# A gated linear-attention and feed-forward block: ScalarE's order, the order of the last stage, and the first tile block by block

## The chip, the cores and the metric

The kernel runs on one core of one Trainium2 chip. The metric is the time of one execution on the device in microseconds (us), lower is better. Engines are named as in the profile: PE is TensorE (matmul), PEld its weight loads, DVE is VectorE, ACT is ScalarE, POOL is GpSimd, SP is SyncE, which issues the transfers.

## The reference

The input `x` has 2048 tokens of 512 features, the only batch. It is normalised over the features to `xn`, and two branches are taken from it:

```
q  = k = elu(xn @ Wqk + bqk)        16 heads of 32
v  = silu(xn @ Wv + bv)
u  = silu(xn @ Wu + bu)
kv = k^T v  per head;   o = q @ kv;   o = layernorm(o) * ln_g + ln_b
s  = (u * o) @ Wo + bo
f  = (silu(xn @ w_gate^T) * (xn @ w_up^T)) @ w_down^T     hidden size 2048
out = x + s * silu(f)
```

All data are float32.

## The kernel before

**Precision.** Each float32 operand of a large product is split into a rounded part (`hi`, type fp32r) and the rest (`lo`); `product` (lines 1156 to 1160) adds three matmuls, hi by hi, hi by lo and lo by hi. ScalarE makes the `hi` parts, VectorE those `lo` parts that belong to activations, and POOL the `lo` parts of weights.

**Tiles and passes.** The tokens go in four tiles of 512, in blocks of 128 tokens. Two passes (`p` = 0, 1) each take two tiles. A pass first makes V (`project_v`, 12 matmuls per block of tokens), then runs 20 *groups* of weights: two for K, two for U, and for each of `c` = 0 to 7 one for the gate and one for the up projection. A group is a product of a 2 by 2 block matrix of weights with a 2 by 2 block matrix of tokens, with seven block products in place of eight (Strassen and Winograd); so POOL makes four sums of weights per group (`weight_sums`), and sums of tokens are made once per pass (`token_sums`, `t_his`, `t_los`).

**One group** (`run_group`, line 1219) issues seven products of six matmuls each, in four PSUM banks A to D. Product 0 goes to bank A. ScalarE copies bank A to `p1` (`snapshot`, line 630), because product 4 is added to the same bank; product 4 waits for that copy. VectorE adds `u2 = B + p1` and `u3 = D + u2` (lines 907 to 918); product 5 waits for `u3`. The four result blocks are `c11`, `c22`, `c21` and `c12`; `c12` comes last. The order on TensorE in a pass, from `c` = 1 on, is: gate group c, `project_down` of c - 1 (48 matmuls, which uses `h` = silu(gate) * up), and the up group c. In pass 0 the transposes of tiles 2 and 3 stand after `project_down` at `c` = 4 and 6 (`transpose_x`). In pass 1 the attention of one tile is spread over the `c`: at odd c `attend` and the statistics of its output, then `z_apply`; at even c its transposes (`transpose_z`).

**Order on the other engines.** Each engine runs its own list, written out by hand, and waits for semaphores. ScalarE's list in the loop over `c` (lines 773 to 802) is: roundings of the up weights (`weight_his(up(p, c))`, four), `snapshot(gate(p, c))`, the three silus and one copy of the gate (`gate_silus`), roundings of the next gate's weights, `x_copy` (tiles 2 and 3), `down_his`, `snapshot(up)`, roundings of `h` (`h_his`), and at c = 3 and 5 of pass 0 the normalisation of tile 2 or 3 (`x_normals`). VectorE's list in the loop stands in lines 1104 to 1134: `u_sums`, the gate's blocks, eight `f_add`, statistics where they are due, `u_sums` and the blocks of up with the `lo` parts of `h`, then `x_shift` or `z_apply`. POOL makes, in the same order as the groups, sums and `lo` parts of weights (`weights`), the `lo` parts of the down weights, and `power`, which turns variance into 1 / standard deviation. SP loads the raw weights of a group into one of two slots as soon as POOL has split the group before in that slot.

**Statistics** (`ln_stats_of`, line 811). Four `bn_stats`, one per block, give means and squared deviations of even and odd elements; seven operations on 128 x 4 numbers make the mean and the variance from them; POOL takes the power; for tile 0 VectorE normalises the blocks (line 883), for the other tiles ScalarE does so with a shift that VectorE makes (`x_shift`, `x_normals`).

**Start.** SP loads tile 0 of x (four blocks), Wv (two halves), bv, tile 1, and the constants. TensorE multiplies an identity to warm up (20 products), transposes tile 0, warms up again (9 products), and makes V; the transposes of tile 1 stand before the last V block of tile 0.

**Last stage.** After the last up group come `project_out(0)`, the last `project_down`, `transpose_z(3)` and `project_out(1)` to `(3)`. `project_out(0)` first waits for all four results of the last group (lines 1313 to 1317), since it uses their banks, and then for the parts of Wo and `y`. VectorE does eight `f_add`, with one `s_take(0, n)` after each of the first four, then `y_los(1)`, which `project_out(1)` waits for (lines 1135 to 1149).

Of the kernel before, what the change touches and what calls it, by code (L numbers as in the profile page):

```python
# [12 lines left out]
P = 128  # L13
TILE = 512
EPS = 1e-5
# [17 lines left out]
def build(nc, x, xT, w_in, w_down, w_v, w_o, bqk, bu, bo, ln_g, ln_b, bv, outT):  # L33
# [13 lines left out]
    with ctx:  # L47
# [6 lines left out]
        def scratch(name, shape):  # L54
# [32 lines left out]
        mean, mean_sum, mean_dif, dev_sum, var_in, var_out = (  # L87
            sb(name, [P, NB]) for name in ("mean", "mean_sum", "mean_dif", "dev_sum", "var_in", "var_out"))
# [27 lines left out]
        ident_ready = sem("ident_ready")  # L116
        half_ready = sem("half_ready")
        ln_stats = sem("ln_stats")
        ln_halves = sem("ln_halves")
        ln_terms = sem("ln_terms")  # L120
        ln_veps = sem("ln_veps")
# [157 lines left out]
        def _(sp):  # L279
            def load_x(i):  # L280
# [4 lines left out]
            def load_wv(p):  # L285
                r = v_ring(p)
                for n in range(2):
                    if p == 1:
                        sp.wait_ge(w_split, parts(r - 2 + n, 4))
                    sp.dma_start(raw_slot(r + n), w_v[:, 2 * n:2 * n + 2, :]).then_inc(w_loaded[(r + n) % 2], 16)  # L290
# [30 lines left out]
            load_x(0)  # L321
            load_wv(0)
# [9 lines left out]
            for p in range(2):  # L332
# [12 lines left out]
                for c in range(NCP):  # L345
# [3 lines left out]
                    elif p == 0:  # L349
                        load_wv(1)  # L350
# [67 lines left out]
        def _(pool):  # L418
            def power(n):
                pool.wait_ge(ln_veps, n + 1)  # L420
                pool.tensor_tensor(rstd[:, :], veps[:, :], half[:, :], ALU.pow).then_inc(ln_rstd, 1)
# [30 lines left out]
            def wv_los(p):  # L452
                for n, (k, part) in enumerate(V_PIECES[p]):
# [24 lines left out]
            power(0)  # L478
            wv_los(0)
# [39 lines left out]
        def _(act):  # L519
# [69 lines left out]
            def x_parts(i):  # L589
                for b in range(NB):  # L590
# [150 lines left out]
            for p in range(2):  # L741
# [678 lines left out]
```

## Time and profile before

| | us |
|---|---|
| median of 3 runs (lowest to highest) | 746.15 (745.36 to 748.05) |
| the profiled execution | 746.37 |
| its span, first to last instruction | 744.4 |
| TensorE busy | 715.2 |
| VectorE busy | 448.5 |
| POOL busy | 398.0 |
| ScalarE busy | 318.3 |
| mean granted clock of TensorE | 0.990 of full speed |

The profile is one execution. A row of a timeline gives the start, the time it took, engine, source line, operation, output and inputs, and how many were merged; in brackets stands how long the engine had been idle before and what released it. Matmuls overlap: one of 128 x 512 is shown with 0.39 us, but the next starts 0.227 us after it, so distances between starts are read, not durations. A releaser is inferred from semaphores.

### The profile page before, as it was taken

What the parts mean: (1) busy time and instruction counts of PE and PEld (TensorE: products, weight loads), DVE (VectorE), ACT (ScalarE), POOL (GpSimd) and SP (SyncE); (2) the same over time, 40 slices, a digit from 0 to 9 for tenths busy, and PEclk for the clock granted to TensorE, in tenths of its full rate; (3) what the DMA queues carried; (4) which work ended last, traced back from release to release, by engine and by line L of the source; (5) the groups of instructions that cost most, each with busy time, mean ns of one, the idle gap of its engine ahead of it and who ended that gap; (6) DMA issues with size and microseconds to landing.
All of it is one profiled execution on the core that took longest, in us unless ns stands there. A gap on an engine that the chain in (4) does not pass through costs nothing.

```text
span 744.4 us, 9417 instructions
## 1 busy us (share of the span) xinstructions
PE 715.2 (96%) x3338; PEld 590.3 (79%) x3338; DVE 448.5 (60%) x692; ACT 318.3 (43%) x560; POOL 398.0 (53%) x397
## 2 busy tenths in 40 slices
PE   7999999999979989998999999999999999999997
PEld 6887887887868777886888887877878787887786
DVE  6576245646745574558655355757575666758663
ACT  4678534334152343444378533334233514433240
POOL 4569586465553636429258576455655556324241
PEclk9999999999999998999999999999999999999999
DMA  6104420402101010103045350106210610432673
GB/s 223 46 32 172 165 85 29 169 29 86 57 28 57 29 57 29 57 29 98 1 170 201 111 197 29 57 30 195 108 37 24 231 57 29 141 114 97 245 281 114
DMA packets 21901, 73.49 MB, mean 99 GB/s; under 512 B 2784, under 2 KB 2784, under 8 KB 18912
## 3 DMA queue, kind: packets, MB, share of 16 engines
q1 hardware_dynamic: 21856, 72.89, 27.7%
q8 instruction: 28, 0.46, 0.2%
q14 instruction: 17, 0.14, 0.1%
HBM read 55.06 MB, written 17.83 MB: 98 GB/s over the span
## 4 chain that ended last, share of the span: by engine, by line
PE 73%; DVE 12%; ACT 7%; issue 3%; POOL 3%; DMA 1%; SPq 0%; DVEq 0%; ACTq 0%; POOLq 0%
PE bank L1158 23%; PE bank L1160 22%; PE bank L1159 22%; DVE hb L992 3%; DVE hb L935 2%; PE bank L1298 2%; PE bank L1259 2%; DVE h_lo L996 1%; DVE rb L833 1%; POOL wop_lo L455 1%; PE bank L1250 1%; ACT wop_hi L541 1%; ACT wop_hi L550 1%; ACT wop_hi L544 1%; ACT p L635 1%
## 5 line engine op out<-in xcount | busy, mean ns | idle before, releaser
L444 POOL TENSOR_TENSOR wop_lo<-raw,wop_hi 128x512 fp32r<-128x512 f32 x80 | 82.7, 1033 | 156.9 <-ACT wop_hi L541 152.4
L1158 PE MATMUL bank<-xt_hi,wop_hi 128*128 128x512 f32 x352 | 139.1, 395 | 5.1 <-DVE u L918 3.8
L1159 PE MATMUL bank<-xt_lo,wop_hi 128*128 128x512 f32 x352 | 138.0, 392 | 0.0
L1160 PE MATMUL bank<-xt_hi,wop_lo 128*128 128x512 f32 x352 | 137.8, 391 | 0.0
L1051 DVE TENSOR_TENSOR f<-f,bank 128x512 f32<-128x512 f32 x112 | 77.0, 687 | 75.8 <-PE bank L1160 75.7
L1158 PE MATMUL bank<-xb_hi,wop_hi 128*128 128x512 f32 x272 | 109.8, 404 | 13.3 <-ACT p L635 10.3
L1160 PE MATMUL bank<-xb_hi,wop_lo 128*128 128x512 f32 x272 | 106.8, 393 | 0.0
L1159 PE MATMUL bank<-xb_lo,wop_hi 128*128 128x512 f32 x272 | 106.7, 392 | 0.0
L444 POOL TENSOR_TENSOR wop_lo<-wsum,wop_hi 128x512 fp32r<-128x512 f32 x80 | 101.5, 1290 | 0.0
L1160 PE MATMUL bank<-h_hi,wd_lo 128*128 128x512 f32 x256 | 99.6, 389 | 0.0
L1159 PE MATMUL bank<-h_lo,wd_hi 128*128 128x512 f32 x256 | 99.6, 389 | 0.0
L1158 PE MATMUL bank<-h_hi,wd_hi 128*128 128x512 f32 x256 | 99.6, 389 | 0.0
L705 ACT ACTIVATE h_hi<-hb 128x512 fp32r<-128x512 f32 x64 | 38.9, 632 | 120.4 <-DVE hb L992 120.4
L461 POOL TENSOR_TENSOR wd_lo<-raw_down,wd_hi 128x512 fp32r<-128x512 f32 x32 | 41.4, 1316 | 84.8 <-ACT wd_hi L574 84.8
L1158 PEld LDWEIGHTS bank<-xt_hi,wop_hi 128*128 128x128 f32 x352 | 66.6, 189 | 22.9 <-DVE u L918 7.8
L1160 PEld LDWEIGHTS bank<-xt_hi,wop_lo 128*128 128x128 f32 x352 | 66.6, 189 | 14.2
L1159 PEld LDWEIGHTS bank<-xt_lo,wop_hi 128*128 128x128 f32 x352 | 66.7, 189 | 13.3
L1158 PEld LDWEIGHTS bank<-xb_hi,wop_hi 128*128 128x128 f32 x272 | 51.5, 189 | 29.9 <-ACT p L635 16.2
L913 DVE TENSOR_TENSOR u<-bank,p 128x512 f32<-128x512 f32 x40 | 27.6, 690 | 67.4 <-PE bank L1160 35.7
L935 DVE TENSOR_TENSOR g<-bank,u 128x512 f32<-128x512 f32 x54 | 37.3, 692 | 41.1 <-PE bank L1160 40.7
L1160 PEld LDWEIGHTS bank<-xb_hi,wop_lo 128*128 128x128 f32 x272 | 51.4, 189 | 11.1
L1159 PEld LDWEIGHTS bank<-xb_lo,wop_hi 128*128 128x128 f32 x272 | 51.6, 190 | 9.7
(118 smaller groups left out, 1186.6 us busy)
## 6 DMA issues: line engine op xcount, KB each, us to landing
raw<-in_w_in SPq DMA_DIRECT2D x40, 512.0 KB, 3.8
raw_down<-in_w_down SPq DMA_DIRECT2D x16, 512.0 KB, 3.4
q_dram<-rb SPq DMA_DIRECT2D x4, 1024.0 KB, 4.9
ra<-q_dram SPq DMA_DIRECT2D x4, 1024.0 KB, 7.2
ra<-u_dram SPq DMA_DIRECT2D x4, 1024.0 KB, 4.9
y_dram<-ra SPq DMA_DIRECT2D x3, 1024.0 KB, 9.3
f<-in_x SPq DMA_DIRECT2D x8, 256.0 KB, 6.1
raw<-in_w_v SPq DMA_DIRECT2D x4, 512.0 KB, 5.2
```

The lines of the kernel that those rows point to most:

```text
L444: pool.tensor_tensor(wop(wop_lo, gamma, op, ops), src, f32(wop(wop_hi, gamma, op, ops)), ALU.subtract)\
L461: pool.tensor_tensor(wd_lo[:, u, :], raw_down[:, u, :], f32(wd_hi[:, u, :]), ALU.subtract)\
L705: act.activation(h_hi[:, i, :], hb[:, i, :], ACT.Copy).then_inc(h_rounded, 1)
L913: dve.tensor_tensor(u2[:, :], bank[BB][:, :], p1[:, :], ALU.add).then_inc(u2_done, 1)
L935: return dve.tensor_tensor(dst, bank[psum][:, :], u[:, :], ALU.add)
L992: dve.tensor_tensor(hb[:, i, :], hb[:, i, :], g[:, i, :], ALU.mult).then_inc(h_done, 1)
L1051: dve.tensor_tensor(f[:, n, :], f[:, n, :], source, ALU.add).then_inc(f_added, 1)
L1158: pe.matmul(out, w[0], a[0], start=first, stop=False, skip_group_check=onto)
L1159: pe.matmul(out, w[0], a[1], start=False, stop=False, skip_group_check=onto)
L1160: return pe.matmul(out, w[1], a[0], start=False, stop=last, skip_group_check=onto)
L1259: last = pe.matmul(bank[kv_bank(t)][:, m * P:(m + 1) * P], knat_home(t)[:, b, m * P:(m + 1) * P], v_home(t)[:, b, m * P:(m + 1) * P], star ...
L1298: last = pe.matmul(bank[4 + b][:, m * P:(m + 1) * P], half_of(ra, 0)[:, m, b * P:(b + 1) * P], kvblk[:, m, :], start=True, stop=True)
```

## The change

- ScalarE: in the loop over `c`, `snapshot(gate)` stands ahead of the roundings of the up weights; `x_normals` of tiles 2 and 3 moves from the end of c = 3 and 5 to a place behind `gate_silus` of c = 4 and 6. At the start the roundings of Wv are interleaved with tile 0, and tile 1 comes ahead of the roundings of the first group and of V's silus.
- Statistics: `bn_aggr` (one per block) and one addition take the place of the seven small operations, everywhere.
- Tile 0: statistics, power and normalisation go block by block; the halves of Wv are loaded between the blocks of x; POOL's splits of Wv stand between the powers; TensorE makes V of a block between the transposes of the later ones. The second warm-up comes after the first block's transposes.
- Last stage: `project_out(0)` waits for each bank by itself, in the order A, B, D, C; one block of `y_los(1)` follows each of the last four `f_add`.

The diff, cut to its core (`x_normal_block` is the line 883 for one block; `x_shift`, `z_apply` and `x_scale_of` differ only in counts and in reading `moments`):

```diff
@@ semaphores and buffers @@
-        mean, mean_sum, mean_dif, dev_sum, var_in, var_out = (
-            sb(name, [P, NB]) for name in ("mean", "mean_sum", "mean_dif", "dev_sum", "var_in", "var_out"))
+        moments = sb("moments", [P, NB, 2])
...
@@ SyncE @@
-            load_x(0)
-            load_wv(0)
+            load_x(0, range(0, 1))
+            load_half_wv(0, 0)
+            load_x(0, range(1, 2))
+            load_half_wv(0, 1)
+            load_x(0, range(2, NB))
             load_bv()
             load_x(1)
...
@@ GpSimd @@
-            def power(n):
-                pool.wait_ge(ln_veps, n + 1)
-                pool.tensor_tensor(rstd[:, :], veps[:, :], half[:, :], ALU.pow).then_inc(ln_rstd, 1)
+            def power(n, blocks=slice(0, NB)):
+
+                pool.wait_ge(ln_veps, NB * n + blocks.stop)
+                pool.tensor_tensor(rstd[:, blocks], veps[:, blocks], half[:, blocks], ALU.pow)\
+                    .then_inc(ln_rstd, blocks.stop - blocks.start)
...
-            power(0)
-            wv_los(0)
+            power(0, slice(0, 1))
+            wv_los(0, range(0, 1))
+            power(0, slice(1, 2))
+            wv_los(0, range(1, 3))
+            power(0, slice(2, 3))
+            power(0, slice(3, 4))
+            wv_los(0, range(3, 5))
             power(1)
...
@@ ScalarE @@
-            wv_his(0)
-            x_parts(0)
+            wv_his(0, range(0, 2))
+            x_parts(0, range(0, 1))
+            wv_his(0, range(2, 5))
+            x_parts(0, range(1, NB))
             x_normals(1)
+            x_parts(1)
             weight_his(group(0, K0), range(0, 3))
-            v_silus(0, range(0, 2))
-            x_parts(1)
-            v_silus(0, range(2, NB))
+            v_silus(0, range(0, NB))
             t_his(0)
...
+                    snapshot(gate(p, c))
                     weight_his(up(p, c))
-                    snapshot(gate(p, c))
                     gate_silus(gate(p, c))
+                    if p == 0 and c in (4, 6):
+                        x_normals(c // 2)
...
                     h_his(C, up(p, c))
-                    if p == 0 and c in (3, 5):
-                        x_normals(2 + c // 4)
@@ VectorE @@
+            def ln_block(b, source):
+
+                dve.bn_stats(stats[:, b, :], source).then_inc(ln_stats, 1)
+
+            def ln_moments_of(n, b):
+
+                dve.wait_ge(ln_stats, NB * n + b + 1)
+                dve.bn_aggr(moments[:, b, :], stats[:, b, :]).then_inc(ln_moments, 1)
+
+            def ln_veps_of(n, blocks):
+                dve.wait_ge(ln_moments, NB * n + blocks.stop)
+                dve.tensor_scalar(veps[:, blocks], moments[:, blocks, 1], EPS, None, ALU.add)\
+                   .then_inc(ln_veps, blocks.stop - blocks.start)
...
+            def x_moments(i, b):
+                dve.wait_ge(x_loaded[i][b], 16)
+                if i == 1:
+                    dve.wait_ge(x_normal, NB)
+                ln_block(b, nat(i)[:, b, :])
+                ln_moments_of(i, b)
+                ln_veps_of(i, slice(b, b + 1))
...
-            x_stats(0)
-            dve.wait_ge(ln_rstd, 1)
-            for b in range(NB):
-                dve.tensor_scalar(nat(0)[:, b, :], nat(0)[:, b, :], mean[:, b:b + 1], rstd[:, b:b + 1],
-                                  ALU.subtract, ALU.mult).then_inc(x_normal, 1)
-            x_los(0, range(0, 2))
-            dve.wait_ge(x_normal, NB)
-            x_stats(1)
+            x_moments(0, 0)
+            x_normal_block(0)
+            x_moments(0, 1)
+            x_los(0, range(0, 1))
+            x_normal_block(1)
+            x_moments(0, 2)
+            x_moments(0, 3)
+            x_normal_block(2)
+            x_los(0, range(1, 2))
+            x_normal_block(3)
+            x_moments(1, 0)
+            x_moments(1, 1)
             x_los(0, range(2, 3))
-            x_shift(1)
+            x_moments(1, 2)
+            x_moments(1, 3)
             x_los(0, range(3, NB))
+            x_shift(1, slice(0, NB))
...
                 f_add(2 * NCP - 1, n)
                 if n < NK:
                     s_take(0, n)
-            y_los(1)
+                else:
+                    y_los(1, range(n - NK, n - NK + 1))
             y_products(NT - 1)
...
@@ TensorE @@
             keep_warm(WARM_UP)
-            transpose_x(0)
-            keep_warm(WARM_UP_X)
...
-                if t == 0:
-                    pe.wait_ge(c11_done, LAST + 1)
-                    pe.wait_ge(u2_done, LAST + 1)
-                    pe.wait_ge(c21_done, LAST + 1)
-                    pe.wait_ge(c12_done, LAST + 1)
-                elif t == 1:
+                if t == 1:
                     pe.wait_ge(s_taken, NK)
...
-                        for m in range(NK):
+                        for m, done in ((BA, c11_done), (BB, u2_done), (BD, c21_done), (BC, c12_done)):
+                            if k == 0:
+                                pe.wait_ge(done, LAST + 1)
                             last = product(bank[s_bank(t, m)][:, :], wo[k][m], y[k], k == 0, k == NK - 1)
...
+            transpose_x(0, range(0, 1))
+            keep_warm(WARM_UP_X)
+            transpose_x(0, range(1, 2))
+            project_v(0, 0)
+            transpose_x(0, range(2, 3))
+            project_v(0, 1)
+            transpose_x(0, range(3, NB))
+            project_v(0, 2)
+            transpose_x(1, range(0, 2))
+            project_v(0, 3)
+            transpose_x(1, range(2, NB))
+            for b in range(NB):
+                project_v(1, b)
             for p in range(2):
-                for i in (2 * p, 2 * p + 1):
-                    for b in range(NB):
-                        if i == 0 and b == NB - 1:
-                            transpose_x(1)
-                        project_v(i, b)
                 if p == 1:
+                    for i in (2, 3):
+                        for b in range(NB):
+                            project_v(i, b)
```

## Rows read from the trace of the kernel before

**Rows 1.** The page, busy time (share of the span) and instructions of each engine

```profile
PE 715.2 (96%) x3338; PEld 590.3 (79%) x3338; DVE 448.5 (60%) x692; ACT 318.3 (43%) x560; POOL 398.0 (53%) x397
```

**Rows 2.** Waits of TensorE over the span: us in total, times, longest us

```profile
PE bank L1158 <- ACT p L635: 10.3, 14, 4.0
...
PE bank L1158 <- DVE u L918: 3.8, 4, 1.1
...
PE bank L1158 <- DVE xb_lo L1066: 1.5, 1, 1.5
...
PE bank L1158 <- POOL wop_lo L509: 1.2, 1, 1.2
```

**Rows 3.** Timeline of TensorE, two stretches: start, us, engine, line, operation [idle before]

```profile
208.38 0.39 PE L1160 MATMUL bank<-xt_hi,wop_lo 128*128 128x512 f32 x1
212.72 0.50 PE L1158 MATMUL bank<-xb_hi,wop_hi 128*128 128x512 f32 x1 [3.96 <-ACT p L635]
...
217.39 0.40 PE L1159 MATMUL bank<-xb_lo,wop_hi 128*128 128x512 f32 x1
...
276.44 0.39 PE L1160 MATMUL bank<-xt_hi,wop_lo 128*128 128x512 f32 x1
280.78 0.80 PE L1158 MATMUL bank<-xb_hi,wop_hi 128*128 128x512 f32 x1 [3.96 <-ACT p L635]
...
285.64 0.41 PE L1160 MATMUL bank<-xt_hi,wop_lo 128*128 128x512 f32 x1
```

**Rows 4.** Windows: busy time (instructions) by engine, granted clock, DMA share, GB/s

```profile
214.00:218.00 4.00, 4.00 (x12) 3.09 (x11) 1.50 (x3) 1.18 (x3) 3.78 (x6) 0.58 0.34 119
```

**Rows 5.** Timeline of ScalarE, pass 0, around c = 4

```profile
207.40 2.93 ACT L579 ACTIVATE rb<-rb,shift,rstd 128x512 f32<-128x512 f32 x4 [0.83 <-DVE shift L844]
...
212.10 0.57 ACT L635 ACTIVATE p<-bank 128x512 f32<-128x512 f32 x1
```

**Rows 6.** Timeline of TensorE, pass 0, c = 5, from before the wait to after it

```profile
245.94 0.39 PE L1160 MATMUL bank<-xt_hi,wop_lo 128*128 128x512 f32 x1
...
249.47 0.39 PE L1158 MATMUL bank<-xb_hi,wop_hi 128*128 128x512 f32 x1
```

**Rows 7.** Timeline of VectorE, pass 0, c = 5

```profile
243.37 1.47 DVE L996 TENSOR_TENSOR h_lo<-hb,h_hi 128x512 fp32r<-128x512 f32 x2
```

**Rows 8.** Timeline of VectorE, pass 1, c = 2

```profile
482.23 2.96 DVE L833 TENSOR_SCALAR rb<-bank,mean,rstd 128x512 f32<-128x512 f32 x4
...
485.82 0.69 DVE L918 TENSOR_TENSOR u<-bank,u 128x512 f32<-128x512 f32 x1
```

**Rows 9.** Timelines of VectorE and POOL, last stage

```profile
680.95 0.69 DVE L935 TENSOR_TENSOR hb<-bank,u 128x512 f32<-128x512 f32 x1
...
704.85 2.49 DVE L1066 TENSOR_TENSOR xb_lo<-raw,xb_hi 128x512 fp32r<-128x512 f32 x4
...
674.07 3.80 POOL L509 TENSOR_TENSOR wop_lo<-raw,wop_hi 128x512 fp32r<-128x512 f32 x3
```

**Rows 10.** Timeline of TensorE, start of the kernel

```profile
1.55 6.73 PE L1165 MATMUL bank<-ident 128*128 128x128 f32 x40 [1.55 <-POOL ident L475]
...
26.09 1.91 PE L1176 MATMUL bank<-ident,f 128*128 128x128 f32 x16
...
41.95 0.39 PE L1158 MATMUL bank<-xb_hi,wop_hi 128*128 128x512 f32 x1
...
59.85 0.50 PE L1158 MATMUL bank<-xt_hi,wop_hi 128*128 128x512 f32 x1 [1.11 <-DVE u L918]
```

**Rows 11.** Timelines of VectorE and POOL, start of the kernel

```profile
3.56 1.32 DVE L814 BATCH_NORM_STATS2 stats<-f 128x6 f32<-128x512 f32 x2 [2.16 <-DMA f<-in_x]
...
7.56 0.17 DVE L818 TENSOR_TENSOR mean_sum<-stats 128x4 f32<-128x4 f32 x1
...
8.57 1.03 POOL L421 TENSOR_TENSOR rstd<-veps,half 128x4 f32<-128x4 f32 x1 [7.07 <-DVE veps L828]
```

**Rows 12.** Line 883, the four normalisations of tile 0: ns min/median/max

```profile
L883 DVE TENSOR_SCALAR f<-f,mean,rstd x4: 949/1484/1490, 9.6 to 13.9; 128x512 f32<-128x512 f32 x4
```

More of the change, by code:

```diff
@@ L279, in _, with load_half_wv, load_x, load_wv_again @@
         def _(sp):
-            def load_x(i):
-                for b in range(NB):
+            def load_half_wv(r, n):
+                sp.dma_start(raw_slot(r + n), w_v[:, 2 * n:2 * n + 2, :]).then_inc(w_loaded[(r + n) % 2], 16)
+            def load_x(i, blocks=range(NB)):
+                for b in blocks:
                     sp.dma_start(nat(i)[:, b, :], x[i * TILE + b * P:i * TILE + (b + 1) * P, :])\
                       .then_inc(x_loaded[i % 2][b], 16)
-            def load_wv(p):
-                r = v_ring(p)
+            def load_wv_again():
+                r = v_ring(1)
                 for n in range(2):
-                    if p == 1:
-                        sp.wait_ge(w_split, parts(r - 2 + n, 4))
-                    sp.dma_start(raw_slot(r + n), w_v[:, 2 * n:2 * n + 2, :]).then_inc(w_loaded[(r + n) % 2], 16)
+                    sp.wait_ge(w_split, parts(r - 2 + n, 4))
+                    load_half_wv(r, n)
             def load_raw(gamma):
@@ L450, in weights, with wv_los @@
                     weight_los(gamma)
-            def wv_los(p):
-                for n, (k, part) in enumerate(V_PIECES[p]):
+            def wv_los(p, which=range(5)):
+                for n in which:
+                    k, part = V_PIECES[p][n]
                     pool.wait_ge(w_hi, parts(v_ring(p), n + 1))
@@ L587, in x_copy, with x_parts @@
                    .then_inc(x_copied, 1)
-            def x_parts(i):
-                for b in range(NB):
+            def x_parts(i, blocks=range(NB)):
+                for b in blocks:
                     tokens = slice(b * P, (b + 1) * P)
@@ L834, in z_apply, with x_shift @@
                                       ALU.subtract, ALU.mult).then_inc(z_normal, 1)
[L836 to L845 removed]
+            def x_shift(n, blocks):
+                dve.wait_ge(ln_rstd, NB * n + blocks.stop)
+                dve.scalar_tensor_tensor(out=shift[:, blocks], in0=moments[:, blocks, 0], scalar=-1.0, in1=rstd[:, blocks],
+                                         op0=ALU.mult, op1=ALU.mult).then_inc(ln_shift, 1)
@@ L847, in x_los, with x_normal_block @@
+            def x_normal_block(b):
+                dve.wait_ge(ln_rstd, b + 1)
+                dve.tensor_scalar(nat(0)[:, b, :], nat(0)[:, b, :], moments[:, b, 0:1], rstd[:, b:b + 1],
+                                  ALU.subtract, ALU.mult).then_inc(x_normal, 1)
             def x_los(i, blocks):
@@ L1165, in keep_warm, with transpose_x @@
                     pe.matmul(bank[7][:, 0:P], ident[:, :], ident[:, :], start=True, stop=True)
-            def transpose_x(i):
-                for b in range(NB):
+            def transpose_x(i, blocks=range(NB)):
+                for b in blocks:
                     out = bank[(b if i < 2 else 4 + b)]
```

53 lines of the change are left out of this document (19 added, 34 removed).

## The prediction

> **What bounds the kernel now.** I read the busy times first, then the waits of TensorE, then its timeline at each of those waits, and last the other engines' timelines beside the same moments. TensorE is busy in 96% of the span [rows 1], so a change can only gain where TensorE stands still or runs at the lower clock. The list of its waits is short [rows 2]: fourteen waits for the ScalarE copy `p` (line 635, `snapshot`) take 10.3 us, four for `u3` (line 918) 3.8 us, and two single waits in the last stage 1.5 and 1.2 us. The reader should see that the fourteen are not alike: the longest is 4.0 us.
>
> The timeline shows what a long wait costs beyond itself. In pass 0, c = 4, the product that adds to bank A starts at 212.72 instead of straight after 208.38, and the products that follow are 0.42 us apart instead of 0.23 until 217.39 [rows 3]. The granted clock from 214 to 218 is 0.58 [rows 4]: most of it ran at 1.2 instead of 2.4 GHz, after an idle of 3.96 us. From 208.38 to 217.39 there are 14 starts at a usual distance of 0.227 us, 3.17 us; 9.01 us went by, so this wait cost 5.84 us. The same count at c = 6, from 276.44 to 285.64, 12 starts, gives 9.20 - 2.72 = 6.48 us [rows 3].
>
> Why the copy is late is seen on ScalarE [rows 5]: four `x_normals` (2.93 us, line 579), then the four roundings of `weight_his(up)` up to 212.1, and only then `snapshot(gate)`. The other twelve waits come from the roundings alone, with 0.2 us of idle each. Their full cost is read from the stretch 245.94 to 249.47: 13 starts, 2.95 us expected, 3.53 taken [rows 6], so 0.58 us.
>
> **The change, part by part.** *Copy ahead of the roundings, and `x_normals` after `gate_silus` of the next c.* ScalarE then does `snapshot(gate)` as soon as `h_his` of the group before is done. At c = 4 that saves the 2.9 us of normalisations and some 2 us of roundings ahead of the copy: it ends near 207.2, and TensorE wants it at 208.6. (`h_his` ended 0.83 us before 207.40, and the copy takes 0.57 [rows 5].) In the ordinary case the copy comes earlier by the four roundings, 1.8 us. The next thing needed is `u3`: VectorE works on the last `h_lo` until 244.84 [rows 7], then `u2` and `u3` at some 0.7 us each end at 246.3; the product that waits for it would start at 247.5. So nothing new waits, and I take both long stalls whole, 5.84 + 6.48 = 12.3 us.
>
> Of the twelve short ones nine count. In pass 1 at c = 2, 4 and 6 VectorE has four `z_apply` blocks ahead of `u2` (482.23 to 485.19) and ends `u3` at 486.51 [rows 8]; that does not depend on the copy, and the product after it waits for `u3` already now (three of the four waits in [rows 2]). There the gain of the copy is given back one product later: 0. The others: 9 x 0.58 = 5.2 us.
>
> What the two moves push back: the roundings for `up` come 0.6 us later, with `project_down` (48 products, 10.9 us by the usual distance) between them and their first use; POOL's splits and SP's next weight load wait behind them and shift by the same 0.6 us, under the same cover. `x_normals` now stands ahead of `weight_his` of the next gate and of `x_copy`; the transposes that need it come after `project_down`. Without that cover each would cost its own 2.93 us. Cost 0.
>
> *Last stage.* `project_out(0)` waited for all four sums of the last group; the last of them (`c12`) runs on VectorE from 680.95 to 681.64 [rows 9], while TensorE is through with the group near 680.8. With one wait per bank, in the order in which the sums come, the first three products of 0.68 us run meanwhile. The profile puts this 1.2 us down to `wop_lo` (line 509), but of its four parts only the first is wanted there, and three were done by 677.9 [rows 9]; I take it as `c12`. With the slow restart (0.2 us of idle cost 0.58 in [rows 6], so about 0.3 more) it is 1.5 us. `y_los(1)` stood behind all eight `f_add`, four blocks from 704.85 to 707.34 [rows 9]; now one goes into each gap behind the last four `f_add`, and only the last is left: 1.8 us of the 1.5 us wait and its restart. `s_take` and `y_los(2)` come no later than before. Sum 3.3 us.
>
> *Start.* Before, statistics of four blocks, one `pow` on POOL and four normalisations stood ahead of the products; the V products and transposes end when the first group starts, at 41.95 [rows 10]. After, block 0: first statistics at 3.56, 0.66 us each, `bn_aggr` and `veps`, `pow` (1.03 us) [rows 11], normalisation (0.95 to 1.49 us) [rows 12]: at most 7.3. TensorE warms up until 8.3 [rows 10] and transposes then. ScalarE's copy and rounding and VectorE's `x_los(0)` end at 10.8; the normalisation of block 1 stands behind that, until about 12. The last piece of Wv becomes the limit of the first V product: POOL does two more `pow` ahead of it, which need the statistics of blocks 2 and 3, until 15.3; then two half splits until 16.8. V block 0 so ends at 17.5. Seven V blocks (12 products, 2.72 us) and six blocks of transposes (16 take 1.91 us [rows 10], 0.48 each) make 21.9 us more: 39.4. One new gap: tile 1 is normalised on ScalarE only after `x_shift`, which waits for a `pow` over all four blocks of tile 1, near 24; about 1 us. First group at 40.4 instead of 41.95; the wait at 59.85 [rows 10] shrinks or stays, as its chain on ScalarE starts some 2 us earlier too. Bounds: 0 (every gap opens) and 4 (no gap, no `u3` wait). I take the middle, 2.0 us, near what the schedule gives.
>
> A price inside this: the four normalisations of tile 0 took 0.95 us at least and 1.48 in the median [rows 12], beside POOL's splits; I have scheduled those of blocks 1 to 3 with 0.7 to 1.2. The Trainium skill (SBUF — State Buffer, "SBUF: two separate sides") says that VectorE and GpSimd share one port pair under an exclusive lock, held for a whole instruction by whoever starts first. This speaks against putting POOL's splits between the normalisations: by that rule every normalisation that meets a split waits for it, each as long as the median here, the start's gain falls to about 1 us and the time is 724.3; the trace agrees so far, since all four ran beside a split and none was as short as a block's statistics.
>
> *Statistics.* `bn_aggr` has no row. Bounds: 0.17 us (a 4-column operation, line 818) and 0.66 us (`bn_stats`) [rows 11]. Seven small operations go per tile, four `bn_aggr` and one sum come: 0.3 us less to 1.6 us more. It reads six numbers per row, so it is nearest to 0.17: 0. In the six later tiles the upper end is at most 9.7 us if nothing covers it.
>
> **Sum.** 12.3 + 5.2 + 3.3 + 2.0 = 22.8 us off the profiled execution of 746.37 (span 744.4 and 2.0 around it): 723.6. The median of the runs is 0.2 lower: 723.3.
>
> **The rivals.** *`u3` is next everywhere.* If VectorE is not free when the copy comes, the nine short waits only change their name, and the long ones shrink to 0.6: gain 11.1 + 3.3 + 2.0, 730 us. For it: pass 1 at even c does just this. Against: 1.2 us of slack in the ordinary case.
>
> *The start loses.* The last piece of Wv, or the `pow` of tile 1 behind POOL's splits, opens gaps so that the first group starts 2 us later than before: 727 us. For it: five small steps of POOL are now in one queue with the splits. Against: before, the same VectorE steps stood ahead of all V products.
>
> *The change does not do what it says in the middle.* The moved `x_normals` make transposes of tiles 2 and 3 late, so the two long stalls reappear behind `project_down`: 735 us. Against it: without the stall the gate group of c = 4 ends at 212.7 (208.6 and 18 products), the normalisations near 217, and `project_down` at 223.6.
>
> *Slower: `bn_aggr` is dear.* It stands in VectorE's queue ahead of `u2` in six later tiles and ahead of everything at the start, 32 in all. If it costs 1.2 us instead of 0.17 and nothing covers it, 33 us are added: 756. It decides from 1.0 us on (22.8 + 3.7 us over 32). For it: `pow` on POOL takes 1.03 us for as few numbers [rows 11]. Against: every small VectorE row is far below.
>
> **How the numbers follow.** Forecast 0.72, `u3` 0.12, start 0.10, middle 0.04, `bn_aggr` 0.02. The range: upwards to the first rival and a bit, 731; downwards the start's upper bound (2 us) and three of the even waits (1.8 us), 719.5. A measurement of this kernel can tell about 0.5%, 3.7 us: faster by more than that in all cases but the dear `bn_aggr` and mixtures of several losses: 0.94; within it 0.04; slower 0.02.
>
> **What would show it.** Right: the waits of TensorE for line 635's copy are gone but for traces; no stretch with a clock below 1 after 20 us; `u3` waits at c = 2, 4, 6 of pass 1 stay at about 0.9 to 1.4 us; the first group starts near 40.4; the two waits of the last stage are below 0.3 us. Wrong: waits for `u3` in pass 0, a wait of the transposes of tile 2 or 3 for `x_normals`, `bn_aggr` above 0.5 us, or V products at the lower clock at the start.

## The result, and the profile after

| | before | after |
|---|---|---|
| median of four runs each, us (lowest to highest) | 745.75 (744.64 to 748.05) | 728.45 (727.64 to 729.23) |
| the profiled execution, its span | 746.37, 744.4 | 729.23, 727.4 |

The ratio is 0.9764, with an interval of 0.9738 to 0.9790: 17.3 us gained, where 22.8 were forecast. The time lies in the range, 5.2 us above the forecast. Two errors of unequal size make that up, and one of them has the wrong sign. The line numbers below are those of the kernel after (`product` is at lines 1193 to 1195, `snapshot` at 647, `u3` at 952).

The page's busy times answer to [rows 1]:

```profile
PE 706.3 (97%) x3338; PEld 588.6 (81%) x3338; DVE 449.7 (62%) x682; ACT 319.4 (44%) x560; POOL 402.6 (55%) x400
```

The waits of TensorE (us in total, times, longest) answer to [rows 2]:

```profile
PE bank L1193 <- DVE u L952: 5.7, 5, 1.4
PE bank L1193 <- POOL wop_lo L461: 3.0, 2, 1.8
PE bank L1193 <- DVE xt_lo L900: 1.7, 1, 1.7
PE bank L1200 <- POOL ident L481: 1.6, 1, 1.6
PE bank L1211 <- DVE f L872: 1.5, 1, 1.5
PE bank L1193 <- DVE hb L969: 1.4, 1, 1.4
PE bank L1211 <- ACT f L590: 0.9, 1, 0.9
PE bank L1340 <- DVE f L1085: 0.6, 1, 0.6
PE bank L1193 <- DVE xb_lo L1100: 0.5, 1, 0.5
```

The fourteen waits for the copy `p` are gone without a remainder, and so is the wait of the last stage that stood at 1.2 us. What is new are three waits at the start: for the last piece of Wv (line 461, 1.8 us), for a token sum's `lo` part (line 900, 1.7) and for tile 1's normalisation (line 590, 0.9). The wait of tile 0's transposes for their normalisation shrank from 3.9 us (line 883 of before) to 1.5 (line 872). The waits for `u3` grew from 3.8 to 5.7 us, and in place of the 1.5 us for `y_los` stand 0.6 us of the last transposes for a late `f_add` and 0.5 us for `y_los` (the last two lines).

ScalarE around c = 4 of pass 0 (timeline: start, us, operation) answers to [rows 5], and the window of the same stretch to [rows 4]:

```profile
206.71 0.63 ACT L717 ACTIVATE h_hi<-hb 128x512 fp32r<-128x512 f32 x1 [1.36 <-DVE hb L1026]
207.24 0.58 ACT L647 ACTIVATE p<-bank 128x512 f32<-128x512 f32 x1
207.72 0.62 ACT L552 ACTIVATE wop_hi<-raw 128x512 fp32r<-128x512 f32 x1
```

```profile
212.00:216.00 4.00, 4.00 (x20) 3.30 (x19) 2.07 (x3) 2.24 (x4) 3.78 (x6) 1.00 0.39 131
```

The copy follows the last rounding of `h` at once, TensorE is busy all the time and its granted clock is 1.00, where it was 0.58.

**Where the time went, stage by stage.** The same instructions of TensorE are found in both traces; the differences of their starts give the gain of each stretch:

| up to | before | after | gain of the stretch | forecast |
|---|---|---|---|---|
| first product of the first group | 41.95 | 41.50 | 0.45 | 1.55 |
| the product that waits for `u3` in the second group | 59.85 | 62.38 | -2.98 | 0.45 |
| V of tile 2, after its wait | 345.34 | 332.52 | 15.35 | 15.2 |
| first product of the last up group | 671.13 | 655.86 | 2.45 | 2.3 |
| last product of `project_down` | 703.82 | 687.01 | 1.54 | 1.5 |
| first product of `project_out(1)` | 707.49 | 690.52 | 0.16 | 1.8 |
| end | 744.4 | 727.4 | 0.03 | 0 |

The two stretches of the start were forecast together, 2.0 us; the schedule gave 1.55 for the first, so 0.45 stands in the second. The middle (15.2 and 2.3: the two long stalls, five and four short ones) and the waits per bank came out as costed. The start lost 2.5 us instead of gaining 2.0, and `y_los` gave 0.16 instead of 1.8.

**The start.** TensorE's timeline (start, us, operation, idle before and its releaser) answers to [rows 10]:

```profile
8.85 0.60 PE L1211 MATMUL bank<-ident,f 128*128 128x128 f32 x4
...
12.94 0.66 PE L1211 MATMUL bank<-ident,f 128*128 128x128 f32 x4 [1.49 <-DVE f L872]
...
17.45 0.50 PE L1193 MATMUL bank<-wop_hi,xb_hi 128*128 128x512 f32 x1 [1.80 <-POOL wop_lo L461]
...
46.08 0.47 PE L1193 MATMUL bank<-xt_hi,wop_hi 128*128 128x512 f32 x1 [1.67 <-DVE xt_lo L900]
...
62.38 0.50 PE L1193 MATMUL bank<-xt_hi,wop_hi 128*128 128x512 f32 x1 [1.14 <-DVE u L952]
```

The V products ran nearly as scheduled (Wv's last piece let them go on at 17.45, the forecast said 16.8). The loss comes after 41.50: a new wait of 1.67 us, and a `u3` that is no earlier relative to the product that wants it. Its cause is on POOL and ScalarE. POOL, in the kernel before and in the one after:

```profile
25.57 1.29 POOL L444 TENSOR_TENSOR wop_lo<-raw,wop_hi 128x512 fp32r<-128x512 f32 x1 [0.85 <-ACT wop_hi L541]
26.82 2.53 POOL L444 TENSOR_TENSOR wop_lo<-wsum,wop_hi 128x512 fp32r<-128x512 f32 x2
33.02 2.43 POOL L468 TENSOR_TENSOR rb<-ra 128x1024 f32<-128x1024 f32 x1 [3.67 <-ACT ra L585]
```

```profile
33.38 1.30 POOL L449 TENSOR_TENSOR wop_lo<-raw,wop_hi 128x512 fp32r<-128x512 f32 x1 [6.43 <-ACT wop_hi L552]
34.64 4.52 POOL L449 TENSOR_TENSOR wop_lo<-wsum,wop_hi 128x512 fp32r<-128x512 f32 x2
39.12 2.39 POOL L474 TENSOR_TENSOR rb<-ra 128x1024 f32<-128x1024 f32 x1
41.47 3.38 POOL L476 TENSOR_TENSOR rb<-ra,rb 128x1024 f32<-128x1024 f32 x1
```

The change puts tile 1's copies on ScalarE ahead of the roundings of the first K group's weights (they start at 32.69, before at 24.88). POOL's list is unchanged: splits of those weights, then the token sums. So POOL sat idle for 6.43 us, then split while VectorE made its own token sums, which stretched two splits from 2.53 to 4.52 us, and came to the first token sum at 39.12 instead of 33.02. The chain of waits from there reads: rounding of the sum on ScalarE at 44.88, the first group's fourth weight part at 47.41 (before 44.88), POOL's weight sums for the next group from 48.76 (before 46.24), the first group's results on ScalarE from 53.4 (before 50.87), `u3` at 61.65, product at 62.38 (before 59.85): 2.5 us late at each step.

**The last stage.** VectorE of the kernel after, then POOL before and after, timelines:

```profile
683.35 0.69 DVE L1085 TENSOR_TENSOR f<-f,bank 128x512 f32<-128x512 f32 x1
683.96 1.34 DVE L1100 TENSOR_TENSOR xb_lo<-raw,xb_hi 128x512 fp32r<-128x512 f32 x1
685.22 0.67 DVE L1085 TENSOR_TENSOR f<-f,bank 128x512 f32<-128x512 f32 x1
685.82 1.18 DVE L1100 TENSOR_TENSOR xb_lo<-raw,xb_hi 128x512 fp32r<-128x512 f32 x1
```

```profile
698.41 5.04 POOL L515 TENSOR_TENSOR hb<-g,hb 128x512 f32<-128x512 f32 x4 [16.40 <-DMA hb<-in_xT]
```

```profile
683.46 6.36 POOL L526 TENSOR_TENSOR hb<-g,hb 128x512 f32<-128x512 f32 x4 [16.71 <-DMA hb<-in_xT]
```

A block of `y_los` takes 1.34 and 1.18 us (the other two 1.17 and 1.16), not the 0.62 of [rows 9], while POOL adds tile 0's output; e4 below shows that this is the reason. A gap between two `f_add` is about 0.67 us wide, so all that follows on VectorE is pushed back.

### The profile page after: what moved, and what is told of

The parts are those of the page before. It is cut to its first block, busy times and chain, and to the rows that moved or that the text cites. A ratio compares the mean times of both kernels' runs of the same rounds, so it can differ in the third digit from the quotient of the medians.

```text
span 727.4 us, 9424 instructions
## 1 busy us (share of the span) xinstructions
PE 706.3 (97%) x3338; PEld 588.6 (81%) x3338; DVE 449.7 (62%) x682; ACT 319.4 (44%) x560; POOL 402.6 (55%) x400
## 4 chain that ended last, share of the span: by engine, by line
PE 86%; DVE 6%; POOL 4%; ACT 2%; issue 2%; DVEq 0%; POOLq 0%; ACTq 0%
PE bank L1193 26%; PE bank L1194 26%; PE bank L1195 26%; PE bank L1331 2%; PE bank L1292 2%; POOL wop_lo L461 1%; DVE rb L848 1%; PE bank L1200 1%; PE bank L1283 1%; PE bank L1211 1%; POOL wop_lo L449 1%; POOL rb L476 1%; PE bank L1340 1%; DVE xb_lo L1100 1%; DVE hb L1026 1%
## 5 line engine op out<-in xcount | busy, mean ns | idle before, releaser
L1193 PE MATMUL bank<-xb_hi,wop_hi 128*128 128x512 f32 x272 | 107.4, 395 | 2.0 <-DVE hb L969 1.4
L449 POOL TENSOR_TENSOR wop_lo<-wsum,wop_hi 128x512 fp32r<-128x512 f32 x80 | 103.7, 1318 | 0.0
L1193 PEld LDWEIGHTS bank<-xb_hi,wop_hi 128*128 128x128 f32 x272 | 51.1, 188 | 13.1 <-DVE hb L969 1.9
L1193 PEld LDWEIGHTS bank<-h_hi,wd_hi 128*128 128x128 f32 x256 | 48.0, 188 | 10.0
```

The source lines that it names most:

```text
L449: pool.tensor_tensor(wop(wop_lo, gamma, op, ops), src, f32(wop(wop_hi, gamma, op, ops)), ALU.subtract)\
L1193: pe.matmul(out, w[0], a[0], start=first, stop=False, skip_group_check=onto)
```

## The experiments

The ratios are to the kernel before on the same chip. (The runs were made on several chips, on which its median was 745.75 to 747.40, so medians of different rows are compared through the ratios.) Each kernel also has a profile, and there the product that waits for `u3` in the second group splits the span into the start and the rest. Starts differ between executions of the same code (see the end), the rest hardly does, so this table does more than the medians alone. The column before the last gives the part of the start that lies behind the first product of the first group:

| run | median | ratio to before (interval) | start, to that product | of it behind the first group's start | rest of the span |
|---|---|---|---|---|---|
| before | 745.75 | 1 | 59.85 | 17.90 | 684.55 |
| after | 728.45 | 0.9764 (0.9738 to 0.9790) | 62.38 | 20.88 | 665.02 |
| e1_middle | 729.38 | 0.9764 (0.9747 to 0.9780) | 58.14 | 17.45 | 666.66 |
| e2_start | 748.06 | 1.0011 (0.9996 to 1.0026) | 60.96 | 20.43 | 683.44 |
| e3_k0_first | 726.45 | 0.9722 (0.9705 to 0.9739) | 58.95 | 17.43 | 664.95 |
| e4_pool_late | 726.69 | 0.9735 (0.9715 to 0.9754) | 61.41 | 20.44 | 663.49 |
| e5_z_split | 723.21 | 0.9688 (0.9670 to 0.9706) | 60.90 | 20.44 | 659.80 |
| e6_norm_back | 734.69 | 0.9832 (0.9816 to 0.9848) | 63.92 | 20.88 | 669.68 |
| e7_start2 | 724.55 | 0.9699 (0.9686 to 0.9712) | 57.84 | 17.61 | 665.16 |
| e8_best | 718.18 | 0.9614 (0.9601 to 0.9627) | 57.98 | 17.08 | 658.32 |
| e9_old_start | 720.19 | 0.9643 (0.9621 to 0.9666) | 60.25 | 17.87 | 658.35 |
| e10_best_again | 718.10 | 0.9617 (0.9599 to 0.9635) | 58.31 | 17.51 | 658.39 |

Theory A is the reading above: the middle gives the whole gain, the start loses by POOL's splits standing between ScalarE and the token sums, and `y_los` collides with POOL's additions. Each run has its rival in the text on record.

**e1_middle: the loop's order alone.** Into the kernel before only this goes:

```diff
+                    snapshot(gate(p, c))
                     weight_his(up(p, c))
-                    snapshot(gate(p, c))
                     gate_silus(gate(p, c))
+                    if p == 0 and c in (4, 6):
+                        x_normals(c // 2)
...
-                    if p == 0 and c in (3, 5):
-                        x_normals(2 + c // 4)
```

> The kernel before with the loop's order on ScalarE alone changed (copy ahead of the roundings, the normalisations of tiles 2 and 3 behind gate_silus). Theory A, the middle is worth what was counted: two long waits 12.3 us, nine short ones 5.2 us, so about 17.5 us less than before (728 us) and no waits for line 635's copy. Rival (u3 is next): about 11 us less (735 us), with waits for u3 in pass 0.

Its ratio is that of the whole change. The rest of its span is 17.89 us shorter than before's, as costed (12.3 + 5.2), and no wait for `p` is left. So statistics, start and last stage together gave nothing that can be measured.

**e2_start: start and statistics alone.** The kernel after with the loop's order and the last stage as before:

```diff
-                    snapshot(gate(p, c))
                     weight_his(up(p, c))
+                    snapshot(gate(p, c))
                     gate_silus(gate(p, c))
...
+            y_los(1)
             y_products(NT - 1)
```

> The changed kernel with the loop's order and the last stage as before, so the start and the statistics alone. Theory A, the start loses: the last product of the second K group that waits for u3 comes 2.5 us later than before (62.4 instead of 59.9 us) and the whole is 2.5 us longer (748 us). Rival, the loss at the start is made up later or is only one of the profiled execution: within 0.5 us of before.

Measured 0.8 us slower, with an interval from 0.3 us faster to 1.9 slower: the 2.5 us are not confirmed by the time, and the rival's "within 0.5 us" is not excluded. Its profile shows POOL's token sum at 38.14 and the new wait of 1.66 us, so the late chain is there; but its start is 1.1 us longer than before's, not 2.5, and its rest 1.1 us shorter. At c = 6 its granted clock is 0.98 and 0.60 in the two windows from 278 to 286, in before 0.60 and 0.54. The profiled execution, 746.19 us, is also 1.9 us shorter than this kernel's median. The size of the start's loss had to come from another run.

**e3_k0_first: the suspected order undone.** In the kernel after:

```diff
             x_normals(1)
-            x_parts(1)
             weight_his(group(0, K0), range(0, 3))
+            x_parts(1)
```

> The changed kernel, but at the start ScalarE rounds the first group's weights (three roundings, 1.6 us) ahead of tile 1's copies instead of behind them. Theory A, the start is lost because POOL's splits of these weights, and the token sums queued behind them, come late: the token sum T3 on POOL starts near 34 instead of 39 us, the wait for the low parts of the token sums in the first group (1.7 us) goes, the first V block of tile 1 starts 1 us later, and the wait for u3 at 62.4 ends near 59: 3 to 3.6 us less than the changed kernel (about 725 us). Rival B, the start is lost to collisions of POOL and VectorE in the token sums: these go on, and the time falls by less than 1 us.

The ratio falls from 0.9764 to 0.9722, 3.1 us, with intervals that just touch, and the profile puts 3.43 us of it into the start and 0.07 into the rest. POOL of this kernel:

```profile
28.58 2.98 POOL L449 TENSOR_TENSOR wop_lo<-wsum,wop_hi 128x512 fp32r<-128x512 f32 x2
32.30 2.69 POOL L474 TENSOR_TENSOR rb<-ra 128x1024 f32<-128x1024 f32 x1 [0.73 <-ACT ra L596]
```

POOL is back at its token sum at 32.30 and now waits for the copy, as it did before the change; the wait for line 900 is gone. The part of the start behind the first group, 20.43 to 20.88 us in all five profiles with the change's order, is 17.43 here, as with the old start (17.45 to 17.90). This one order on ScalarE was the start's loss. It has a price ahead of the first group: V of tile 1 now waits 0.73 us for its `lo` parts, and the first group starts 33.94 us after the first transposes instead of 32.65. The profile hides this, because in this execution the warm-up happened to end 1.27 us earlier than in the kernel after (see the end). So of the 3.43 us some 2.2 would be left in like executions, an estimate from these numbers.

**e4_pool_late: POOL kept away from `y_los`.** Tile 0's additions wait for all of `y`:

```diff
             for t in range(NT - 1):
                 pool.wait_ge(xt_loaded[t], 16)
+                if t == 0:
+                    pool.wait_ge(y_split, 2 * NK)
```

> The changed kernel, but POOL's output additions of tile 0 wait until y_los(1) is done. Theory A, the four y_los blocks took 1.17 to 1.34 us instead of 0.62 because POOL's additions run beside them: they fall to about 0.62 us, the waits before and in project_out(1) (0.6 and 0.5 us) go, and the time falls by 1.0 to 1.6 us (about 727 us). Rival, they are slow for another reason (what ScalarE or the transfers do): they stay above 1.1 us and the time stays.

VectorE and POOL of this kernel:

```profile
683.02 0.68 DVE L1102 TENSOR_TENSOR xb_lo<-raw,xb_hi 128x512 fp32r<-128x512 f32 x1
683.77 0.69 DVE L1087 TENSOR_TENSOR f<-f,bank 128x512 f32<-128x512 f32 x1
684.38 0.69 DVE L1102 TENSOR_TENSOR xb_lo<-raw,xb_hi 128x512 fp32r<-128x512 f32 x1
```

```profile
687.92 6.92 POOL L528 TENSOR_TENSOR hb<-g,hb 128x512 f32<-128x512 f32 x4 [22.11 <-DVE xb_lo L1102]
```

With POOL out of the way a block takes 0.68 to 0.69 us, and both waits before `project_out(1)` are gone. By the ratios the gain is 2.2 us, but the intervals overlap; by the rest of the span it is 1.53 us. That is the missing 1.6 us of the forecast. (The additions now collide with four later operations of VectorE, `y_products`, which take 5.80 us instead of 2.48; no wait of TensorE comes of it.)

**e5_z_split: the waits at even c of pass 1.** The forecast took these as not reached by the copy. Here `u2` and `u3` come ahead of the four `z_apply` blocks:

```diff
                     u_sums(gate(p, c))
-                    gate_blocks(gate(p, c))
+                    if p == 1 and c % 2 == 0:
+                        z_blocks(NT + c // 2 - 1, o_block, half_of(rb, 0), range(0, 2))
+                        c22(gate(p, c), g[:, BLOCK_22, :])
+                        z_blocks(NT + c // 2 - 1, o_block, half_of(rb, 0), range(2, NB))
+                        c21(gate(p, c), g[:, BLOCK_21, :])
+                        c12(gate(p, c), g[:, BLOCK_12, :])
+                    else:
+                        gate_blocks(gate(p, c))
...
-                        z_apply(NT + s, o_block, half_of(rb, 0))
+                        if c == NCP - 1:
+                            z_apply(NT + s, o_block, half_of(rb, 0))
```

> The changed kernel, but in pass 1 at c = 2, 4 and 6 VectorE makes u2 and u3 before the blocks of z_apply, two of these ahead of c22 and two behind it. Theory A, z_apply ahead of u2 alone sets the three waits for u3 that are left there (1.42 us of idle, 1.6 to 1.7 us each with the restart): they go, 4.7 to 5.0 us less than the changed kernel (about 723.5 us). Rival, the wait moves on to the product that needs c22, or to project_down, which needs all four blocks: less than 2 us gained.

VectorE at c = 2 of pass 1 in the kernel after (the first line shows three of the four blocks), then TensorE's wait there, and VectorE in this kernel:

```profile
469.51 2.24 DVE L848 TENSOR_SCALAR rb<-bank,moments,rstd 128x512 f32<-128x512 f32 x3
471.67 0.68 DVE L947 TENSOR_TENSOR u<-bank,p 128x512 f32<-128x512 f32 x1
472.38 0.69 DVE L952 TENSOR_TENSOR u<-bank,u 128x512 f32<-128x512 f32 x1
```

```profile
473.13 0.50 PE L1193 MATMUL bank<-xt_hi,wop_hi 128*128 128x512 f32 x1 [1.42 <-DVE u L952]
```

```profile
467.32 0.69 DVE L950 TENSOR_TENSOR u<-bank,p 128x512 f32<-128x512 f32 x1
468.05 0.69 DVE L955 TENSOR_TENSOR u<-bank,u 128x512 f32<-128x512 f32 x1
468.65 1.52 DVE L851 TENSOR_SCALAR rb<-bank,moments,rstd 128x512 f32<-128x512 f32 x2
```

The three waits of 1.42 us are gone and the rest of the span is 5.22 us shorter, 1.7 us per wait. So VectorE's four blocks were what kept the gain of the copy back at these three places, as [rows 8] had been read.

**e6_norm_back: which half of the loop's order did it.** `x_normals` back at the end of c = 3 and 5, the copy still first:

```diff
-                    if p == 0 and c in (4, 6):
-                        x_normals(c // 2)
...
+                    if p == 0 and c in (3, 5):
+                        x_normals(2 + c // 4)
```

> The changed kernel, but the normalisations of tiles 2 and 3 back at the end of c = 3 and 5, ahead of the copy (which stays ahead of the roundings). The copy then ends near 2.3 us after TensorE wants it, at c = 4 and 6 of pass 0. Theory A, the long waits cost 4.1 us of standing still and 1.7 to 2.4 us of lower clock after it, and a wait half as long costs only itself: two waits of about 2.1 us of idle, 2.4 us each, 5 us more than the changed kernel (about 733 us), granted clock 1.0 behind them. Rival, the clock falls after the shorter wait too: 4 us each, 8 us more (736 us).

TensorE of this kernel at c = 4, and the window:

```profile
210.71 0.39 PE L1195 MATMUL bank<-xt_hi,wop_lo 128*128 128x512 f32 x1
213.20 0.50 PE L1193 MATMUL bank<-xb_hi,wop_hi 128*128 128x512 f32 x1 [2.10 <-ACT p L647]
213.53 0.39 PE L1194 MATMUL bank<-xb_lo,wop_hi 128*128 128x512 f32 x1
213.76 0.40 PE L1195 MATMUL bank<-xb_hi,wop_lo 128*128 128x512 f32 x1
```

```profile
212.00:216.00 4.00, 2.80 (x12) 2.18 (x13) 2.08 (x3) 3.66 (x8) 2.26 (x2) 1.00 0.00 0
```

It is 5.1 us slower than the change by the ratios, 4.66 by the rest of the span. Three starts take 3.05 us (210.71 to 213.76) where 3 x 0.227 are usual: this wait costs 2.4 us, 0.3 more than its idle time, and the clock stays at 1.00. In the kernel before, 3.96 us of idle cost 5.84. So of the 12.3 us forecast for the two long stalls, the copy's place gave some 7.6, and moving `x_normals` on top of it some 4.7 (the other order was not run). The copy's place took 1.86 us of idle time off each of the two stalls, and the fall of the clock with it.

**e7_start2: the start mended further.** e3 with 12 and 14 warm-up products, and Wv's last pieces split ahead of two powers:

```diff
-WARM_UP, WARM_UP_X = 20, 9
+WARM_UP, WARM_UP_X = 12, 14
...
+            wv_los(0, range(3, 5))
             power(0, slice(2, 3))
             power(0, slice(3, 4))
-            wv_los(0, range(3, 5))
```

> As e3 (roundings of the first group's weights ahead of tile 1's copies), with two more edits at the start: 12 instead of 20 products of the first warm-up and 14 instead of 9 of the second, and POOL splits the last piece of Wv ahead of the powers of blocks 2 and 3. Theory A, the end of the first warm-up holds up the transposes of block 0 (ready at 6.0 us, done at 9), and the last piece of Wv holds up the first V product by 2.2 us: transposes of block 0 near 6.7, no wait in the first V product, wait for u3 in the second group ends near 57, 1.5 to 2.5 us less than e3 (about 724 us). Rival, the chain of tile 1 (statistics, power, shift, normalisations) sets the start whatever tile 0 does: within 0.7 us of e3.

```profile
10.57 0.66 PE L1211 MATMUL bank<-ident,f 128*128 128x128 f32 x4 [0.39 <-DVE f L872]
...
23.23 1.94 PE L1211 MATMUL bank<-ident,f 128*128 128x128 f32 x8 [2.14 <-ACT f L590]
```

On TensorE's timeline the V products no longer wait for Wv, but a wait of 2.14 us for tile 1's normalisation opens instead, and the granted clock falls to 0.64 from 22 to 26 us. By the profiles the start gained 1.1 us over e3; the ratios say 1.7, with intervals that overlap. Half of the rival was right: what is won ahead of tile 1 is partly waited for at tile 1.

**e8_best and e10_best_again: all four edits together** (those of e3, e4, e5 and e7, nothing else; the two kernels are the same, run on two chips).

> All four edits together (e3, e4, e5, e7). Theory A, they lie in separate stretches and add: about 3 + 1.4 + 4.8 + 2 us less than the changed kernel, 717 us, with no wait of TensorE above 1.5 us after the first 30 us. Rival, one of them gives back what another saves: 720 us or more.

> e8 once more, on the same chip as e9. Both theories: 717 to 719 us; what counts is its distance to e9.

718.18 and 718.10 us, ratios 0.9614 and 0.9617: as theory A had it (717, and 717 to 719), and faster than both kernels, by 11.2 us than the change (0.0150 of 746). The rest of the span is 6.70 us shorter than after's; e4's 1.53 and e5's 5.22 make 6.75. What still waits on TensorE in e8:

```profile
PE bank L1224 <- ACT f L592: 1.9, 1, 1.9
...
PE bank L1206 <- DVE hb L974: 1.4, 1, 1.4
PE bank L1206 <- POOL wop_lo L461: 1.2, 1, 1.2
```

**e9_old_start: is block by block worth anything?** The kernel before with its own start and statistics, and with the loop's order, the last stage, e4 and e5:

```diff
@@ the kernel before @@
+                    snapshot(gate(p, c))
                     weight_his(up(p, c))
-                    snapshot(gate(p, c))
...
+                if t == 0:
+                    pool.wait_ge(y_split, 2 * NK)
...
+                    if p == 1 and c % 2 == 0:
+                        z_blocks(NT + c // 2 - 1, o_block, half_of(rb, 0), range(0, 2))
```

> The kernel before with the loop's order, the last stage, POOL's later additions (e4) and the split z_apply (e5): all that e8 has except the start and the statistics, which are as before. Theory A, the block-by-block start, once mended as in e3 and e7, is worth about 1 us (the wait for u3 in the second K group ended at 57.8 and 58.0 in e7 and e8, at 59.9 in before and 58.1 in e1): 0.2 to 2 us slower than e8 on the same chip. Rival, it is worth nothing even so: the same as e8 or faster.

e10 is 2.1 us faster on the same chip. The intervals of the ratios overlap, but every run of e10 lies below every run of e9 (718.47 at the most, 718.61 at the least). The profiles put 1.94 us of it into the start and nothing (0.04) into the rest. So the start block by block, with the edits of e3 and e7, is worth about 2 us in these runs; as it was made (e2) it gave nothing. What is left of it at an undisturbed clock is not shown: 1.58 of the 1.94 us lie ahead of the first group, where the granted clock of e9 fell,

```profile
14.00:18.00 4.00, 4.00 (x20) 4.00 (x21) 4.00 (x6) 2.08 (x4) 1.55 (x2) 0.50 0.35 103
```

and in e1, where the same old start ran at 1.00, the product that waits for `u3` comes at 58.14, no later than in e10 (58.31). That the rests agree also shows that the new statistics cost or give nothing there.

## Why the prediction was right and wrong

**The middle: right, in mechanism and size.** Forecast 17.5 us, measured 15.35 + 2.45, and e1 alone gives 17.9. A long stall was taken with its fall of the clock, 5.84 and 6.48 us instead of 3.96, and e6 shows that the difference was real: a wait of 2.1 us, at a clock of 1.00, costs 2.4. With the idle time alone for the two long stalls the forecast would have been 13.1 us. (One reading was loose: at c = 4 the products behind the wait were 0.23 to 0.34 us apart up to 213.99 and some 0.42 apart only from there. The sum takes the two ends and does not change.) The three places in pass 1 that were left out gave nothing, and there the wait for `u3` went from 0.9 [rows 2] to 1.42 us; e5 confirms the reason. The rival "`u3` is next everywhere" was right in those three places only. Nor did the transposes of tiles 2 and 3 wait.

**Waits per bank: right.** 1.54 us for 1.5; the profile had put this wait down to line 509 of POOL, and the step's reading that it was `c12` held, since the change touched only the waits for the banks.

**Statistics: right.** `bn_aggr` had no row and was priced by the nearest, 0.17 us. Its group of instructions (ns min/median/max) after:

```profile
L830 DVE BATCH_NORM_AGGREGATE moments<-stats x32: 144/151/182, 4.3 to 657.0; 128x2 f32<-128x6 f32 x32
```

**The start: wrong in sign, 4.5 us off.** The step that failed is the half sentence "its chain on ScalarE starts some 2 us earlier too". It looked at tile 1, which does come ahead, and not at what had been moved behind it: the three roundings of the first group's weights, then POOL's splits that wait for them, then the token sums that stand behind the splits in POOL's list. The text on moved steps in the loop followed POOL and SP; at the start it did not. The bounds of 0 to 4 left out a loss for the same reason. The rival "the start loses" came near in time (727 us), but by luck: it named other places, Wv's last piece and tile 1's `pow`. The first group came 1.1 us late (41.50 for 40.4). Of that, Wv's last piece has 0.65 at the most (17.45 for 16.8), mostly because the warm-up before it ended near 8.85 instead of 8.3, and tile 1's wait was no longer than forecast (0.94 us, about 1). The unnamed chain cost 3.4 (20.88 us from the first group to that product, before 17.90, forecast 17.45). That it is a loss does not rest on one profile: the three with the old start reach that product at 58.14 to 60.25 (before, e1, e9), the five with the change's start at 60.90 to 63.92 (after, e2, e4, e5, e6), on average 2.5 us later. The chain's 3 us stand behind the first group in each of the five (the table's column); what differs between executions lies ahead of it. The time bears out a smaller loss: e2's interval ends at 1.9 us. How much of the start's loss a median run keeps is left open between 0 and 2.5 us.

The price beside it was right in kind. The four normalisations of tile 0 took 0.55, 1.50, 0.54 and 0.95 us on VectorE's timeline; the two long ones started 0.04 and 0.14 us after a split of POOL's, the two short ones met no split.

**`y_los`: wrong in size, 1.8 forecast and 0.16 measured.** The step that failed is "now one goes into each gap", at the 0.62 us of [rows 9], a duration measured with POOL idle. In the kernel before, POOL's four additions ran from 698.41 to 703.45 and the four blocks from 704.85, so they missed each other by 1.4 us. The span is 17 us shorter and `y_los` begins 21 us earlier, so it moved 4 us forward within the last stage, onto the additions; POOL's timeline was not read at the place where the blocks would land. In the rows above, `f_add` (one input in PSUM) keeps its 0.67 to 0.69 us beside POOL and `y_los` (both inputs in SBUF) doubles. The Trainium skill (SBUF — State Buffer, "SBUF: two separate sides") says just this: an operation of VectorE with two SBUF inputs shares a port pair with GpSimd operations that read SBUF, and whoever starts first holds it for the whole instruction. The trace agrees, and e4 shows it from the other side: 0.68 us without POOL. The prediction weighed the rule at the start and not here.

**The sum.** 22.8 forecast, less 4.5 (start) and 1.6 (`y_los`), and 0.3 more in the other stretches: 17.0 us, the difference of the spans.

## What to carry to other kernels

When a step is moved forward in one engine's list, write down what it has overtaken, and follow each overtaken step into the lists of the engines that it feeds; the loss here was two engines further on. A gap-filler keeps the duration of its row only if its new neighbours are those of the row (`y_los` took 0.68 us without POOL beside it and 1.16 to 1.34 with it), so look at the other engine in the slot where the filler will land. Price a stall by the distance of starts from before it to where the usual distance is back, not by its idle time, and split the span at one instruction that all versions have: that took the noise of the start out of the comparisons here.

## What was not expected of the hardware

The clock at the start is not the same in each execution. With the old start the granted clock between 10 and 18 us was 0.82 and 0.75 in the kernel before, 0.77 and 0.50 in e9, and 1.00 in e1, whose start is 1.7 us shorter than before's with the same code. The change's start kept 1.00 in four of the five profiles that have it (after, e2, e4, e5). In e6 it did not, though the waits ahead were the same (1.49 and 1.80 us):

```profile
18.00:22.00 4.00, 4.00 (x15) 3.25 (x14) 1.82 (x6) 1.23 (x2) 0.00 (x0) 0.61 0.83 288
```

In that window TensorE has 15 instructions, in the kernel after 23 at a clock of 1.00, and e6's start is 1.5 us longer. With e7's start the clock fell behind tile 1's wait in all three profiles (0.64 and 0.94; 0.85 and 0.73; 0.79 and 0.78, windows of 4 us). So waits of about 2 us brought the clock down at the start in some executions, and at c = 4 in e6 not. What tells these apart was not tried.

The first warm-up, 20 times the same product, ended at 9.0 us in the kernel after and at 7.7 in e3, with no change to it. In windows of 1 us from 2.5 us on, TensorE has 6 or 7 instructions up to 7.5 us in the kernel after and 7 up to 4.5 us in e3, and 10 to 12 in the windows behind; the granted clock reads 1.00 in all of them, so the profile does not show what sets this moment. In the old order this was hidden, since the transposes waited for the normalisation until 11.17 (before; 9.65 and 9.75 in e9 and e1); in the new one block 0 is ready at 6.0 and the first transposes start when the warm-up ends (8.85 above). All that follows moves with it: from the first transposes to the first group it is 32.62 to 32.65 us in the kernel after, e2, e4 and e5, though the first transposes start at 7.81 to 8.85 (in e6, with the lower clock, 34.12). So the new start has made the end of the warm-up a limit.
